# Image 1's statistics chain in three chunks, and each reload issued directly behind the store that frees its slot

### What does this kernel compute?

```python
# x: (16, 64, 256, 256) float32
def _se_branch(z, w1, b1, w2, b2):
    h = jnp.einsum('bcl,oc->bol', z, w1) + b1[None, :, None]
    h = jax.nn.relu(h)
    h = jnp.einsum('bol,co->bcl', h, w2) + b2[None, :, None]
    return jax.nn.sigmoid(h)

def conv(v):                                   # v = group_norm(x), 32 groups of 2 channels
    zt = _se_branch(jnp.mean(v, axis=2), w1, b1, w2, b2)
    zf = _se_branch(jnp.mean(v, axis=3), w1, b1, w2, b2)
    out = zf[:, :, :, None] * zt[:, :, None, :]
    out = jnp.einsum('bctf,oc->botf', out, wf) + bf[None, :, None, None]
    dcomp = jnp.where(out > THRESHOLDS[None, :, None, None], out, 0.0)   # 23 thresholds
    out = jnp.einsum('bktf,ck->bctf', dcomp, wf2) + bf2[None, :, None, None]
    return out * v

x = x + conv(_gn(x))
```

### Which lines change?

Image 1's statistics are spread over chunks 2 to 11 of the output pass, with eight units ahead of chunk 0 and none behind chunks 0 and 1 (before: five ahead, then three or two behind each of chunks 0 to 10). TensorE's fold goes by units of half a chunk and follows the same table. TURN moves from 10 to 11, and the chain's steps are written within chunks 12, 13 and 14 (before: 11 to 15). The load of chunk 24 + g stands directly behind the store of chunk g in the queue (before: behind the store of chunk g + 1). Image 0's first part has its units and compares in another order.

```diff
--- before.py
+++ after.py
@@ -67,10 +67,10 @@
 
 
 
-FIRST_UNITS = 5
-UNITS = [3, 3, 3, 3, 3, 2, 2, 2, 2, 2, 2]
+FIRST_UNITS = 8
+UNITS = [0, 0, 2, 2, 3, 2, 3, 2, 3, 2, 3, 2]
 TURN = len(UNITS) - 1
-FOLD_FIRST = 2
+FOLD_FIRST = 3
 assert FIRST_UNITS + sum(UNITS) == BLOCKS * CH
 
 
@@ -275,12 +275,11 @@
             for g in range(RING):
                 load(g)
             store_first()
-            store(1)
             load(RING)
-            for g in range(2, CH):
+            for g in range(1, CH):
                 store(g)
-                if RING + g - 1 < B * CH:
-                    load(RING + g - 1)
+                if RING + g < B * CH:
+                    load(RING + g)
             for g in range(CH, END):
                 store(g)
             store_end()
@@ -321,10 +320,10 @@
             widen(2)
             for g in range(B * CH):
                 compress(g)
+                if g == TURN + 2:
+                    invert(1)
                 if g + 3 < B * CH:
                     widen(g + 3)
-                if g == TURN + 1:
-                    invert(1)
 
         @block.scalar
         def _(act):
@@ -388,10 +387,10 @@
             for g in range(B * CH):
                 if g == TURN + 1:
                     mean_squares(1)
-                if g == TURN + 4:
-                    gate(1)
                 if g + 2 < B * CH:
                     copy_s(g + 2)
+                if g == TURN + 2:
+                    gate(1)
                 add_mean(g)
 
         @block.vector
@@ -429,7 +428,7 @@
                 dve.wait_ge(rstd_done, b + 1)
                 nc.vector.tensor_scalar(gates[:, b, F:F + NROWS], bn[:, :, 1], mean[:, b, 0:1], rstd[:, b, 0:1],
                                         ALU.subtract, ALU.mult).then_inc(zin_done, 1)
-                dve.wait_ge(folded, CH * (b + 1))
+                dve.wait_ge(folded, BLOCKS * CH * (b + 1))
                 nc.vector.tensor_scalar(gates[:, b, 0:F], sums[b], mean_side[:, b:b + 1], rstd[:, b, 1:2],
                                         ALU.subtract, ALU.mult).then_inc(zin_done, 1)
 
@@ -492,19 +491,20 @@
             units(1)
             relu(0)
             out_weights(0)
+            units(3)
+            weigh(0)
             units(2)
-            weigh(0)
-            units(FIRST_UNITS - 3)
             compare(0)
+            units(FIRST_UNITS - 6)
             compare(1)
             for g in range(B * CH):
+                if g == TURN + 3:
+                    weigh(1)
                 scale(g, 0)
                 if g == TURN + 1:
                     moments(1)
-                if g == TURN + 3:
+                if g == TURN + 2:
                     relu(1)
-                if g == TURN + 4:
-                    weigh(1)
                 scale(g, 1)
                 if g + 2 < B * CH:
                     compare(g + 2)
@@ -512,22 +512,21 @@
                     units(UNITS[g])
                 if g == TURN:
                     total(1)
+                if g == TURN + 1:
+                    means(1)
                 if g == TURN + 2:
-                    means(1)
-                if g == TURN + 3:
                     out_weights(1)
 
         @block.tensor
         def _(pe):
-            def fold(g):
-                b, i = divmod(g, CH)
-                wait_loaded(pe, g)
-                for k in range(BLOCKS):
-                    for r in range(ROWS):
-                        side = r % SIDES
-                        last = nc.tensor.matmul(sums[b][side * C:(side + 1) * C], fold_w,
-                                                ring[:, g % RING, k, r], start=(i + k == 0 and r < SIDES),
-                                                stop=(i == LAST and k == BLOCKS - 1 and r >= ROWS - SIDES))
+            def fold(b, unit):
+                i, k = divmod(unit, BLOCKS)
+                wait_loaded(pe, b * CH + i, [k])
+                for r in range(ROWS):
+                    side = r % SIDES
+                    last = nc.tensor.matmul(sums[b][side * C:(side + 1) * C], fold_w, ring[:, (b * CH + i) % RING, k, r],
+                                            start=(unit == 0 and r < SIDES),
+                                            stop=(unit == BLOCKS * CH - 1 and r >= ROWS - SIDES))
                 last.then_inc(folded, 1)
 
             def group_sums(b):
@@ -584,37 +583,36 @@
                         last.then_inc(gain_done, 1)
 
             pe.wait_ge(fold_loaded, 16)
-            for g in range(CH):
-                fold(g)
+            for unit in range(BLOCKS * CH):
+                fold(0, unit)
             pe.wait_ge(par_loaded, 16)
             group_sums(0)
             squeeze(0)
             spread_rstd(0)
-            fold(CH)
             excite(0)
-            fold(CH + 1)
+            fold(1, 0)
             spread_s(0)
+            fold(1, 1)
             spread_s(1)
+            fold(1, 2)
             pe.wait_ge(wout_done, WOUT)
             folds = FOLD_FIRST
             for g in range(B * CH):
                 if g == CH:
                     pe.wait_ge(wout_done, 2 * WOUT)
                 gain(g, 0)
-                if g + 2 < B * CH and g + 2 != CH:
+                if g == TURN + 3:
+                    excite(1)
+                if g + 2 < B * CH:
                     spread_s(g + 2)
                 if g == TURN + 1:
                     group_sums(1)
-                if g == TURN + 3:
+                gain(g, 1)
+                if g == TURN + 2:
                     squeeze(1)
                     spread_rstd(1)
-                gain(g, 1)
-                if g == TURN + 3:
-                    excite(1)
-                if g + 2 == CH:
-                    spread_s(g + 2)
-                while folds < CH and folds < FOLD_FIRST + (14 * (g + 1) + TURN) // (TURN + 1):
-                    fold(CH + folds)
+                while folds < FIRST_UNITS + sum(UNITS[:g + 1]):
+                    fold(1, folds)
                     folds += 1
 
 
```

### What does the profiler show before the change?

One profiled execution on the slowest core, in us unless ns is written; L12 is line 12 of the kernel. 1 busy time (PEld: TensorE's weight loads), 2 busy tenths in 40 slices (PEclk: granted clock), 3 DMA queues, 4 the chain that ended last, 5 costly groups with the idle time before them and its releaser, 6 DMA issues.

```text
span 239.1 us, 2856 instructions; the slowest of 8 cores (232.4 to 239.1 us)
## 1 busy us (share of the span) xinstructions
PE 176.6 (74%) x1060; PEld 92.5 (39%) x1060; DVE 187.9 (79%) x251; ACT 106.2 (44%) x84; POOL 86.3 (36%) x101
## 2 busy tenths in 40 slices
PE   0686678575596998977771995778689999999830
PEld 0343334332343654534440452434244454444310
DVE  0478878786466899999986499668779999999960
ACT  2000000000005634455553165447679999999970
POOL 0000000000103834444443044048097777877620
PEclk9999979997769999999997799799999999999995
DMA  7999999999999166999999978904547877778777
GB/s 210 293 317 345 337 337 343 343 311 373 330 341 333 73 162 199 271 289 259 317 334 337 332 227 201 398 3 178 219 175 307 348 312 308 307 308 352 329 311 237
DMA packets 10621, 67.61 MB, mean 283 GB/s; under 512 B 1264, under 2 KB 1264, under 8 KB 2928
## 3 DMA queue, kind: packets, MB, share of 16 engines
q1 hardware_dynamic: 10320, 67.11, 81.3%
q10 hardware_dynamic: 288, 0.32, 0.6%
HBM read 33.88 MB, written 33.55 MB: 282 GB/s over the span
## 4 chain that ended last, share of the span: by engine, by line
DMA 35%; PE 20%; DVE 18%; ACT 10%; POOL 6%; issue 6%; SPq 1%; ACTq 0%; DVEq 0%
DMA ring<-x 32%; DVE ring L474 9%; PE ps_w L582 6%; ACT ring L366 6%; DVE bn L406 5%; PE ps_f L528 5%; PE ps_s L569 5%; POOL dcomp L305 5%; DMA out<-ring 3%; ACT dcomp L353 3%; DVE maskb L460 2%; PE ps_w L528 1%; PE ps_h L544 1%; POOL wide L315 1%; ACT dcomp L358 1%
## 5 line engine op out<-in xcount | busy, mean ns | idle before, releaser
L406 DVE BATCH_NORM_STATS2 bn<-ring 128x6 f32<-128x512 f32 x128 | 80.3, 690 | 21.5 <-DMA ring<-x 21.4
L305 POOL TENSOR_TENSOR dcomp<-dcomp,maskb 128x512 f32<-128x512 f32 x64 | 73.3, 1167 | 45.6 <-DVE maskb L460 45.6
L474 DVE SCALAR_TENSOR_TENSOR ring<-ring,small,ps_w 128x1024 f32<-128x1024 f32 x63 | 79.1, 1275 | 9.5 <-PE ps_w L582 9.4
L582 PE MATMUL ps_w<-dcomp,wout 64*128 64x512 f32 x256 | 70.6, 623 | 12.4 <-DVE ring L474 6.4
L366 ACT ACTIVATE ring<-ring,small 128x2048 f32<-128x2048 f32 x30 | 60.1, 2004 | 36.0 <-DVE ring L474 36.0
L528 PE MATMUL ps_w<-ring,par 128*64 128x256 f32 x256 | 37.4, 446 | 23.0 <-DMA ring<-x 15.8
L353 ACT ACTIVATE dcomp<-ps_s,par 128x1024 f32<-128x1024 f32 x31 | 36.9, 1191 | 18.9 <-PE ps_s L569 18.9
L528 PE MATMUL ps_f<-ring,par 128*64 128x256 f32 x256 | 35.1, 425 | 10.0 <-DMA ring<-x 10.0
L569 PE MATMUL ps_s<-gates,wide 64*128 64x256 f32 x256 | 34.9, 388 | 4.6 <-DVE wide L445 2.0
L582 PEld LDWEIGHTS ps_w<-dcomp,wout 64*128 64x128 f32 x256 | 23.9, 189 | 35.9 <-POOL dcomp L305 21.2
L528 PEld LDWEIGHTS ps_w<-ring,par 128*64 128x64 f32 x256 | 19.9, 159 | 40.1 <-DMA ring<-x 19.9
(11 more groups left out here) (38 smaller groups left out, 27.9 us busy)
## 6 DMA issues: line engine op xcount, KB each, us to landing
ring<-x SPq DMA_DIRECT2D x30, 1024.0 KB, 12.5
out<-ring SPq DMA_DIRECT2D x30, 1024.0 KB, 4.4
ring<-x SPq DMA_DIRECT2D x4, 512.0 KB, 12.0
out<-ring SPq DMA_DIRECT2D x3, 512.0 KB, 5.3
out<-ring SPq DMA_DIRECT2D x2, 256.0 KB, 5.4
par<-packed ACTq DMA_DIRECT2D x1, 283.5 KB, 10.4
par<-packed ACTq DMA_DIRECT2D x1, 32.0 KB, 6.4
```

The source lines that it names most:

```text
L305: nc.gpsimd.tensor_tensor(d, d, maskb[:, g % MASKS, n], ALU.mult).then_inc(compared, 1)
L406: last = nc.vector.bn_stats(bn[:, row:row + 2].rearrange("p r m -> p (r m)"), ring[:, g % RING, k, 2 * j:2 * j + 2].rearrange("p r f -> p ...
L474: nc.vector.scalar_tensor_tensor(out=xs, in0=xs, scalar=m, in1=ps_w[:, n], op0=ALU.subtract, op1=ALU.mult).then_inc(scaled, 1)
L582: last = nc.tensor.matmul(ps_w[:, n, k], wout[rows, b], dcomp[rows, g % COPIES, n], start=True, stop=True)
```

### How long did it take before?

| what | value |
|---|---|
| time, median of 3 runs | 238.99 us (237.49 to 245.65) |
| the profiled execution's own time | 240.91 us |
| its span on the slowest core (cores 232.4 to 239.1) | 239.1 us |
| VectorE busy | 187.9 us (79%) |
| TensorE busy | 176.6 us (74%) |
| ScalarE busy | 106.2 us (44%) |
| GpSimd busy | 86.3 us (36%) |
| moved by DMA | 67.61 MB, mean 283 GB/s |
| chain that ended last | DMA 35%, TensorE 20%, VectorE 18%, ScalarE 10% |

### Faster or slower?

The kernel now needs 2.8% more time.

The changed kernel takes 245.66 us (median of 4 runs, 243.49 to 247.76) against 238.64 us for the kernel before on the same chip: ratio 1.028, 95% interval 1.017 to 1.039. It is slower, clear of the noise, though the interval does not settle whether by more than 2%; 232.3 us were forecast. All ratios compare fast runs alone, since in some executions of either kernel the cores of one die are slower, so they differ a little from the ratios of the medians.

A forecast was written before the change was run, and what follows sets the result against it. Bound by loads and VectorE until image 1's statistics are complete, then by the engines' 3.3 us per chunk plus the chain. Gains of 3.3 + 1.5 + 2.5, about 7 us, take 239 to 232.3 us, range 228.0 to 238.0.

The forecast's parts named there:

- the size of the lap: Reloads during image 1's statistics: stores and loads alternate in pairs of about 7 to 8 us, about six after the second reload.
- counter-case: Stores behind loads land in over 9 us, starving last reloads; statistics end 8 us later, about 244 us; slower by over 2%: 0.06.
- its sum: Whole kernel: 3.3 + 1.5 + 2.5, about 7 us gained, from 239 to 232 us.
- chunk 11 done: End of image 1's statistics: near 152 us, hardly earlier, but with chunk 11 already through; 3.3 us gained.
- the fold by halves: After the statistics: folding by half chunks and a shorter wait before the next scale give 1 to 2 us.
- the packed chain: Behind the statistics: the chain in three chunks returns 2 to 3 of the 7 us lost over seven chunks.
- The early stall of VectorE: Ahead of chunk 1: TensorE has five folds to catch up, costing VectorE about 3 us early on.

### Why was the prediction wrong?

**The main cause.** The kernel became slower because the reload was placed directly behind the store that frees its slot, in one queue that issues in written order. The queue now waits for the landing of the very last transfer that it holds, and the last reload is issued at 149.9 us instead of 139.3 us (medians of the eight cores). With this order alone in the kernel before, it took 252.76 us against 243.6 us, ratio 1.040; with this order alone taken back in the changed kernel, it took 235.42 us, ratio 0.971 to the kernel before on the same chip, and 0.961 on another chip. The rest of the change is a gain.

**How it works.** A lap is the time from the issue of one reload to the issue of the next. In it the queue issues the load of chunk 24 + g and right behind it the store of chunk g + 1, then waits for that store. In the changed kernel the reload issued at 143.54 us is used from 150.18 us on, and the store issued at 143.96 us has landed at 152.83 us: one behind the other, 6.6 and 8.9 us after their issue. Only then does the queue issue again, with nothing left under way. Five consecutive microseconds around that issue in the changed kernel (stretch, us, busy time of each engine, granted clock of TensorE, DMA share, GB/s):

```profile
150.00:151.00 1.00, 0.80 (x4) 0.53 (x6) 0.82 (x2) 0.00 (x0) 0.00 (x0) 0.50 1.00 426
151.00:152.00 1.00, 1.00 (x8) 0.51 (x6) 1.00 (x3) 0.00 (x0) 0.00 (x0) 0.50 0.70 295
152.00:153.00 1.00, 1.00 (x8) 0.62 (x6) 0.68 (x2) 0.00 (x0) 0.00 (x0) 0.50 0.17 25
153.00:154.00 1.00, 1.00 (x8) 0.24 (x6) 0.00 (x0) 0.00 (x0) 0.00 (x0) 0.50 0.17 33
154.00:155.00 1.00, 1.00 (x4) 0.51 (x6) 0.00 (x0) 0.00 (x0) 0.00 (x0) 0.77 0.74 221
```

For about 2 us per lap the DMA engines move almost nothing: the end of the store's completion and the start of the next load. The lap before shows it in fifths of a microsecond, around the reload issued at 143.54 us:

```profile
142.40:142.60 0.20, 0.20 (x4) 0.10 (x2) 0.20 (x1) 0.00 (x0) 0.12 (x1) 1.00 0.11 41
142.60:142.80 0.20, 0.20 (x4) 0.07 (x2) 0.00 (x0) 0.00 (x0) 0.00 (x0) 1.00 0.01 0
...
144.40:144.60 0.20, 0.20 (x4) 0.05 (x2) 0.00 (x0) 0.20 (x1) 0.00 (x0) 1.00 0.00 0
144.60:144.80 0.20, 0.20 (x4) 0.15 (x4) 0.13 (x1) 0.20 (x1) 0.00 (x0) 1.00 1.66 205
```

The last bytes of the store move at about 142.5 us, its landing releases the queue about 1.0 us later, and the first bytes of the load move at about 144.6 us, 1.1 us after its issue. With laps of 9.2 us these 2.1 us are the difference to the 7.1 us of the changed kernel with the old order, whose engines were 97% busy. That the last bytes and the waiter's release lie apart is what the Trainium skill says in "DMA: Bandwidth & Descriptors", section "Anatomy of one DMA — SWDGE (gpsimd) path": a fixed part of about 2 us per transfer, most of it the receipt of the last write. Its figure is for transfers issued from GpSimd; the gap here, in SyncE's queue, has the same size, but only about half of it lies ahead of the release. The same page of the Trainium skill, section "Queues, rings and completion order", has each DMA engine consume its ring in order; the store landing about 2.7 us after the load issued just ahead of it (152.83 against 150.18) fits that, though the Trainium skill adds there that completions need not follow this order.

**The step that failed: the size of the lap.** The prediction saw that the queue would stand still for each landing store, and put the laps at 7 to 8 us, the last reload at 143 us and the total of the statistics near 152 us. Measured on the core that was profiled as slowest: 58.2 us for the six laps from the reload of chunk 25 (94.61 us) to that of chunk 31 (152.83 us), 9.7 us each, and the total at 162.65 us. The first of these laps took 12.0 us, with a store that needed 11.6 us to land; the other five took 9.1 to 9.3 us. Over the eight cores the median lap was 9.3 us. The prediction gives no working for its 7 to 8 us; the row that it had was a store of the kernel before, which took 7.87 us to land, but there the wait for a landing overlapped a load already queued, and a load and a store went through in 7.2 us on average (6.7 to 8.5). Two transfers plus an exposed start and completion were needed here, and the prediction left the latter out. It named the outcome as its counter-case (stores landing in over 9 us, total near 160 us, 244 us) and gave it 6%. That case hit the total and nearly the time, but not quite by its own mechanism: most stores landed in 8.7 to 8.9 us, and it was the empty 2 us per lap that made the laps long. Nor do its 244 us follow from its sum, in which statistics 8 us later turn 232 us into 240; that 244 lies near the measured 245.66 us is in part luck.

**Steps that held.** The total now comes with chunk 11 done, worth 3.3 us; and from the total to the end of the seventh chunk behind it the kernel before took 186.05 - 152.84 = 33.2 us, the changed kernel 192.61 - 162.65 = 30.0 us, and the changed kernel with the old queue order 29.7 us. That is 3.2 to 3.5 us (2.9 to 3.7 by the medians of the eight cores: 32.8, 30.0 and 29.1 us) where 4 us were forecast for the fold by halves and the packed chain together; how it divides between the two was not measured. The packing was the smaller by one chunk than described: the steps of the chain stood within chunks 11 to 14 before, four chunks and not five, the last one on VectorE at 173.00 us between the two halves of chunk 14. The forecast gain of 7 us is what the schedule alone gave: 8.2 us in one set of runs (243.6 to 235.42) and 10.1 us in another (244.68 to 234.56); by the runs that the ratios rest on, 8.5 and 9.4 us. In the changed kernel the late statistics, with the total at 158.9 us instead of 150.9 (medians), took more than that away again.

**The early stall of VectorE.** About 3 us were forecast for TensorE's five folds ahead of chunk 1. In the changed kernel (TensorE first, then VectorE with its idle time in brackets):

```profile
79.86 4.54 PE L527 MATMUL ps_f<-ring,par 128*64 128x256 f32 x40
```

```profile
85.51 1.28 DVE L473 SCALAR_TENSOR_TENSOR ring<-ring,small,ps_w 128x1024 f32<-128x1024 f32 x1 [3.58 <-PE ps_w L581]
```

VectorE idled 3.58 us behind them. The kernel with the old queue order has the same stall (3.36 us) and is faster all the same, so this is not the cause; how much a lighter catch-up would give was not tried.

**What stays open.** The order costs 4.0% in the old schedule and 6.2% in the new one; where both kernels ran on one chip, the slowest core's span grew by 9.5 us and by 14.4 us. The traces place the difference ahead of the total: the new order made the last reload 12.7 us later in the old schedule and 15.9 us later in the new (medians of the eight cores; the trace of the kernel before is from another chip). Laps with the new order took 9.3 us in both; with the old order they took 7.1 us in the old schedule and 6.8 us in the new, so about 2 us of the difference lie in the six laps. Why the new schedule runs the shorter laps with the old order, and what the rest is, is not shown. It does not touch the cause: median laps of 9.3 us appear in every run with the new order, and of 6.8 to 7.1 us with the old.

### What carries over to other kernels?

In a queue that issues in written order, a transfer that waits for another to land should have at least one more transfer issued between the two. Here that meant to place a reload one store later than the one that frees its slot; the wait then no longer emptied the DMA engines (97% busy against 70%). Issuing "as early as the dependency allows" can be later in fact, because everything behind the wait is held back too. When such an order is judged, look at the DMA engines' share over the stretch in fine slices, not at the time to landing of one transfer: here loads that landed in 6.6 us instead of 10.8 us went with a slower kernel. Before a schedule change is given up, time its parts alone; this one hid a gain of 3 to 4% behind a loss of 4 to 6%.

### What did the runs show of the hardware beyond that?

The order of two issues 0.4 us apart was worth 4 to 5%. With the load ahead of the store the changed kernel stood at 1.022 and 1.028 of the kernel before; with the store ahead, and the same wait between the laps, at 0.981. TensorE's granted clock also showed the late reloads. The engine idled 4.57 us for a reload, up to 150.20 us; meanwhile the clock fell from 1.00 to 0.50, the lower of its two levels (1.2 GHz), and it stayed there until about 154.4 us. The fold of one whole chunk, 16 matmuls, then took 3.68 us, where 32 such matmuls (two chunks) at full clock in the kernel before took 3.67 us.
